# The fold by row blocks around the norm's sums, and weight sums made once and reloaded

### What does this kernel compute?

```python
def _L0_ffn_ref(x, w1, b1, w2, b2):
    h = gelu(einsum('bse,eh->bsh', x, w1) + b1)          # 1024 -> 4096
    return einsum('bsh,he->bse', h, w2) + b2             # 4096 -> 1024

def _L0_attn_ref(T, ...):
    rms = sqrt(mean(T * T) + 1e-6)
    x, z = split((T / rms * norm_scale) @ in_w.T + in_b)
    xc = depthwise_conv3(x) + dw_b
    x_conv = xc @ pw_w.T + pw_b
    y = (ssm(x_conv, f_win, ...) + flip(ssm(flip(x_conv), b_win, ...))) * sigmoid(z)
    return T + y @ out_w.T + out_b                       # ssm: u = x @ win.T, scan over time, @ wout.T

x = T                                                    # [4, 4096, 1024]
x = x + 0.5 * ffn(layernorm(x)); x = x + attn(layernorm(x)); x = x + 0.5 * ffn(layernorm(x))
```

### What was edited?

The fold's outer loop runs over the eight row blocks k of `pw_w`, each with its own semaphore, with all eight outputs open in eight PSUM banks. The first norm's two statistics come between the fold's two stages, and the constant product moves to bank 5. The load of the first activations moves from the ACT queue to the SP queue behind `pw_w`. VectorE evacuates the fold before it makes the norm's sums, and does the rest of the norm before it reads the constant. GpSimd makes the weight sums in pass 0 alone and stores each finished set of seven blocks (128 x 3584 floats instead of the 128 x 2048 that the weights have) to `w_sc`; passes 1 to 7 load these.

```diff
+    ap_wsc = dram("w_sc", [16, 2, 128, WS], "Internal")
...
                 for p in range(2):
                     n = 2 * (s % 2) + p
-                    e.dma_start(out=pv(O_W + n * WS, 2048), in_=src[c, 2 * (t % 2) + p]).then_inc(w_in[n], 16)
+                    if q == 0:
+                        if s >= 2:
+                            e.wait_ge(w_out[n], 16 * (s // 2))
+                        e.dma_start(out=pv(O_W + n * WS, 2048), in_=src[c, 2 * (t % 2) + p]).then_inc(w_in[n], 16)
+                    else:
+                        if s < 18:
+                            e.wait_ge(w_out[n], 16 * 8)
+                        e.dma_start(out=pv(O_W + n * WS, WS), in_=ap_wsc[t, p]).then_inc(w_in[n], 16)
...
             for k in range(DC):
-                e.dma_start(out=pv(P_PW + k * 1024, 1024), in_=ap_pw[k * 128:(k + 1) * 128, :]).then_inc(pw_in, 16)
+                e.dma_start(out=pv(P_PW + k * 1024, 1024), in_=ap_pw[k * 128:(k + 1) * 128, :]).then_inc(pw_in[k], 16)
+            load(0, ap_in)
...
         def _(e):  # gpsimd
-            for n in range(NQ * 32):
+            for n in range(32):
...
                 e.tensor_tensor(out=a(S4), in0=a(A12), in1=a(S2), op=ALU.subtract).then_inc(combined, 1)
+                e.wait_ge(combined, n + 1)
+                e.dma_start(out=ap_wsc[n // 2, n % 2], in_=pv(O_W + (n % 4) * WS, WS)).then_inc(w_out[n % 4], 16)
...
-                    if p == 1:
-                        e.wait_ge(con_ev, 1)
-                    e.wait_ge(*{1: (vt_ev, 6), 6: (vt_ev, 8), 5: (var_ev, 1)}[p])
+                    e.wait_ge(*{1: (vt_ev, 6), 6: (vt_ev, 8), 5: (con_ev, 1)}[p])
...
-            e.wait_ge(pw_in, 16 * 9)
-            for d in range(DC):
-                if d >= 4:
-                    e.wait_ge(fold_ev, d - 3)
-                for k in range(DC):
-                    mm = e.matmul(PS[:, d % 4, :128], pv(P_PW + k * 1024 + d * 128, 128), pv(P_WIN + k * 128, 128),
-                                  start=k == 0, stop=k == DC - 1)
-                mm.then_inc(fold_mm, 1)
+            e.wait_ge(win_in, 16)
+            for k in range(DC):
+                e.wait_ge(pw_in[k], 16)
+                for d in range(DC):
+                    mm = e.matmul(PS[:, d, :128], pv(P_PW + k * 1024 + d * 128, 128), pv(P_WIN + k * 128, 128),
+                                  start=k == 0, stop=k == DC - 1, skip_group_check=True)
+            mm.then_inc(fold_mm, 1)
             e.wait_ge(fold_ev, DC)
+            aux(("mean", 0))
+            aux(("msq", 0))
             e.wait_ge(inx_in, 16 * DC)
...
-            aux(("mean", 0))
-            aux(("msq", 0))
...
-                                e.wait_ge(combined, 2 * s + 2)
+                                e.wait_ge(combined, min(2 * s, 30) + 2)
...
-            e.dma_start(out=pv(O_XB[0], DC * GW).rearrange("p (k t) -> p k t", k=DC),
-                        in_=ap_in[:, 0:GW].rearrange("(k p) t -> p k t", p=128)).then_inc(x_in[0], 16)
...
             squares(0, range(DC))
+            mean_out(0)
             for d in range(DC):
-                e.wait_ge(fold_mm, DC + d + 1)
+                e.wait_ge(fold_mm, d + 2)
                 act(pv(P_VT + d * 384, 384), PS[:, d % 4, :384], AF.Copy).then_inc(vt_ev, 1)
-            mean_out(0)
-            root1(0)
+                if d == 0:
+                    root1(0)
...
-            sums(0, range(DC))
+            e.wait_ge(fold_mm, 1)
             for d in range(DC):
-                e.wait_ge(fold_mm, d + 1)
-                src = PS[:, d % 4, :128]
+                src = PS[:, d, :128]
                 for j in range(3):
                     ts(pv(P_WJ + d * 384 + j * 128, 128), src, sc(SDW + 3 * d + j), 0.0, ALU.mult, ALU.add)
                 ts(pv(P_WT + d * 128, 128), src, 1.0, 0.0, ALU.mult, ALU.add).then_inc(fold_ev, 1)
+            sums(0, range(DC))
...
-            e.wait_ge(fold_mm, 17)
-            ts(sc(SCON, 2), PS[:, 0, :2], 1.0, 0.0, ALU.mult, ALU.add).then_inc(con_ev, 1)
-            tt(sc(SCON + 3), sc(SCON + 1), sc(COL_BBAR), ALU.mult)
             variance(0)
             normalize(0, range(DC))
             combine(O_LNX, O_LNT, 0, half(0), lnt_ok)
             combine(O_LNX, O_LNT, 2, half(0), lnt_ok)
+            e.wait_ge(fold_mm, 10)
+            ts(sc(SCON, 2), PS[:, 5, :2], 1.0, 0.0, ALU.mult, ALU.add).then_inc(con_ev, 1)
+            tt(sc(SCON + 3), sc(SCON + 1), sc(COL_BBAR), ALU.mult)
```

More of the change, by code:

```diff
@@ L148, in build_nc @@
         sem = lambda n: es.enter_context(nc.semaphore(n))
-        small_in, pw_in, inx_in, ones = sem("small_in"), sem("pw_in"), sem("inx_in"), sem("ones")
+        small_in, win_in, inx_in, ones = sem("small_in"), sem("win_in"), sem("inx_in"), sem("ones")
+        pw_in = [sem("pw_in%d" % k) for k in range(DC)]
         x_in = [sem("x_in0"), sem("x_in1")]
         w_in, combined = [sem("w_in%d" % i) for i in range(4)], sem("combined")
+        w_out = [sem("w_out%d" % i) for i in range(4)]
         side_in = [sem("side_in0"), sem("side_in1")]
@@ L322, in _ @@
             e.dma_start(out=pv(P_WIN, 1024).rearrange("p (k n) -> p k n", k=DC),
-                        in_=ap_win.rearrange("(k p) n -> p k n", p=128)).then_inc(pw_in, 16)
+                        in_=ap_win.rearrange("(k p) n -> p k n", p=128)).then_inc(win_in, 16)
             for k in range(DC):
-                e.dma_start(out=pv(P_PW + k * 1024, 1024), in_=ap_pw[k * 128:(k + 1) * 128, :]).then_inc(pw_in, 16)
+                e.dma_start(out=pv(P_PW + k * 1024, 1024), in_=ap_pw[k * 128:(k + 1) * 128, :]).then_inc(pw_in[k], 16)
+            load(0, ap_in)
             for k in range(DC):
@@ L524, in _ @@
                 mm.then_inc(fold_mm, 1)
-            e.wait_ge(vt_ev, 5)
+            e.wait_ge(var_ev, 1)
             e.wait_ge(prm_v, 3)
             for k in range(DC):
-                e.matmul(PS[:, 0, :2], pv(P_WT + k * 128, 128), sc(SRC + 2 * k, 2), start=k == 0, stop=False)
+                e.matmul(PS[:, 5, :2], pv(P_WT + k * 128, 128), sc(SRC + 2 * k, 2), start=k == 0, stop=False)
             for k in range(DC):
-                mm = e.matmul(PS[:, 0, :2], pv(P_WIN + k * 128, 128), sc(SPBZ + 2 * k, 2), start=False, stop=k == DC - 1)
+                mm = e.matmul(PS[:, 5, :2], pv(P_WIN + k * 128, 128), sc(SPBZ + 2 * k, 2), start=False, stop=k == DC - 1)
             mm.then_inc(fold_mm, 1)
-            aux(("mean", 0))
-            aux(("msq", 0))
             for q in range(NQ):
```

### What did one profiled run look like?

The page is one execution under the profiler, slowest core; times in us unless marked ns, Lnnn a source line. Parts: engine busy times, 40 slices in busy tenths (PEclk is TensorE's granted clock), DMA queues, the critical chain, the costliest instruction groups (busy, mean ns, idle before and its releaser), DMA issues.

```text
span 3907.9 us, 44957 instructions; the slowest of 8 cores (3895.2 to 3907.9 us)
## 1 busy us (share of the span) xinstructions
PE 3803.6 (97%) x16704; PEld 3150.7 (81%) x16704; DVE 1497.9 (38%) x1854; ACT 529.9 (14%) x893; POOL 1357.5 (35%) x1029
## 2 busy tenths in 40 slices
PE   6799999999999999999999999999999999999999
PEld 4588878888888888888885588887778877888888
DVE  3422465423453334532342332452234422452222
ACT  1201111021110212100110100110011200111001
POOL 1234443234342343434400044344334333344443
PEclk9899999999999999999999999999999999999999
DMA  4322222232123321232253122224222422213221
GB/s 147 103 86 78 74 87 97 87 118 99 71 97 97 121 87 71 97 93 87 103 161 126 60 87 92 97 87 145 81 76 103 146 81 76 87 72 111 90 90 69
DMA packets 81844, 374.97 MB, mean 96 GB/s; under 512 B 7648, under 2 KB 13920, under 8 KB 48864
## 3 DMA queue, kind: packets, MB, share of 16 engines
q1 hardware_dynamic: 71488, 352.63, 25.8%
q10 hardware_dynamic: 10144, 19.48, 1.5%
HBM read 344.82 MB, written 27.26 MB: 95 GB/s over the span
## 4 chain that ended last, share of the span: by engine, by line
PE 92%; DVE 4%; DVEq 1%; DMA 1%; ACT 1%; issue 1%; SPq 0%; ACTq 0%
PE ps L473 76%; PE ps L435 5%; PE ps L455 5%; DVE pool L744 3%; PE ps L426 2%; DVEq L743 1%; PE ps L522 1%; PE ps L447 1%; DVE pool L752 1%; ACT pool L580 1%; DMA pool<-wz_r 1%; DMA pool<-pw_w 1%; PE ps L513 0%; SPq L325 0%; PE ps L416 0%
## 5 line engine op out<-in xcount | busy, mean ns | idle before, releaser
L473 PE MATMUL ps<-pool 128*128 128x256 f32 (+2 forms) x14336 | 3169.1, 382 | 52.2 <-DVE pool L744 50.5
L473 PEld LDWEIGHTS ps<-pool 128*128 128x128 f32 x14336 | 2707.7, 189 | 514.3 <-issue 80.3
L744 DVE TENSOR_TENSOR pool<-ps,pool 128x512 f32<-128x512 f32 (+2 forms) x924 | 655.4, 709 | 2139.6 <-PE ps L473 1969.3
L395 POOL TENSOR_TENSOR pool<-pool 128x512 f32<-128x512 f32 x256 | 345.0, 1348 | 2436.3 <-DMA pool<-w2s 1287.8
L744 DVE TENSOR_TENSOR pool<-pool 128x528 f32<-128x528 f32 (+2 forms) x692 | 645.4, 933 | 107.7 <-ACT pool L580 47.9
L397 POOL TENSOR_TENSOR pool<-pool 128x512 f32<-128x512 f32 x256 | 339.8, 1327 | 37.0 <-issue 0.9
L400 POOL TENSOR_TENSOR pool<-pool 128x512 f32<-128x512 f32 x256 | 339.2, 1325 | 37.0 <-issue 0.9
L398 POOL TENSOR_TENSOR pool<-pool 128x512 f32<-128x512 f32 x256 | 348.7, 1362 | 0.0
L580 ACT ACTIVATE pool<-pool,smalls_s 128x256 f32<-128x256 f32 (+5 forms) x448 | 243.2, 543 | 294.9 <-DVE pool L744 267.8
L435 PE MATMUL ps<-pool 128*128 128x264 f32 (+2 forms) x1024 | 229.4, 384 | 9.8 <-DMA pool<-wz_r 9.8
L435 PEld LDWEIGHTS ps<-pool 128*128 128x128 f32 x1024 | 197.1, 193 | 38.9 <-issue 10.5
(11 more groups left out here) (35 smaller groups left out, 300.9 us busy)
## 6 DMA issues: line engine op xcount, KB each, us to landing
pool<-w1s SPq DMA_DIRECT2D x128, 1024.0 KB, 6.9
pool<-w2s SPq DMA_DIRECT2D x128, 1024.0 KB, 6.9
pool<-wz_r SPq DMA_DIRECT2D x32, 512.0 KB, 4.7
pool<-ow_r SPq DMA_DIRECT2D x32, 512.0 KB, 3.6
pool<-gate_sc ACTq DMA_DIRECT2D x16, 512.0 KB, 6.8
pool<-x_sc SPq DMA_DIRECT2D x4, 2048.0 KB, 10.4
out_fm<-pool SPq DMA_DIRECT2D x32, 256.0 KB, 8.9
pool<-T_fm SPq DMA_DIRECT2D x3, 2112.0 KB, 11.8
```

The lines of the kernel that those rows point to most:

```text
L395: e.tensor_tensor(out=a(S1), in0=a(A21), in1=a(A22), op=ALU.add)
L473: mm = e.matmul(PS[:, BANK[p] + i, :n], pv(O_W + (2 * (s % 2) + i) * WS + which + k * 128, 128), moving(off_b, off_t, operand, k, n), star ...
L744: return e.tensor_tensor(out=out, in0=a, in1=b, op=op)
```

### How fast was the old version?

| what | value |
|---|---|
| time, median of 3 runs | 3928.87 us (3928.34 to 3935.55) |
| time of the profiled execution | 3909.49 us |
| its span, slowest core | 3907.9 us (all cores 3895.2 to 3907.9) |
| PE busy | 3803.6 us, 97% |
| DVE / ACT / POOL busy | 38% / 14% / 35% |
| DMA | 374.97 MB moved, mean 96 GB/s |
| mean granted TensorE clock of each core | 0.993 to 0.995 of full speed |

### What happened to the run time?

Change in run time: -0.47%.

The changed kernel is a little faster: the ratio of its time to that of before is 0.9953 with a 95% interval of 0.9938 to 0.9968, or 18.5 us (13 to 24 us) of 3928.87 us. The profiled execution after took 3907.57 us, its slowest core 3906.0 us.

What follows compares the result with a forecast made beforehand. TensorE was taken to bound the kernel, hardly resting once the first product starts, so the gain lies in the prologue. Sum: 3928.9 - 31 (prologue) - 3 (weight sums) = 3895 us, range 3880 to 3912.

Steps and rivals of the forecast that it cites:

- 29 to 32 us from the prologue: Before the products: fold by row blocks and hidden norm let the first product start near 98 to 101 us, 29 to 32 us earlier.
- 2 to 5 us behind it: After the first product: less GpSimd traffic may speed VectorE, for which PE waits 22.7 us, and give 2 to 5 us.
- The norm, which stood open between fold and products: Prologue: the second stage's 43.21 us hide the whole norm, whose last 20.57 us stood open before.
- The constant's products: Prologue, just before the first product: 3.5 us added for the constant.
- The larger loads: Passes loading stored sums: a 3.7 MB weight pair takes about 13 to 15 us, hidden in a slot of about 26 us.
- late loads in every pass: Four slots in each of 7 passes: loads 10 us late, about 280 us less 30 saved, near 4180 us; slower: chance 0.06.
- how far the fold's end moves: Prologue: pw_w in by about 22 to 25 us, without the activations ahead of it, and the fold done 2 us later.
- the second stage starting at about 51 us: Prologue: evacuations and sums follow each other to about 51 us, hardly earlier than the 53.25 us of before.
- The chain on VectorE: Prologue, between the fold's stages: evacuations and sums, hidden under the wait before, now in sequence, about 13 and 12 us.
- The norm's two statistics: Prologue, in front of the fold's second stage: the prediction gave them no term of their own.
- That less GpSimd work speeds VectorE: After the first product: GpSimd was not what PE waited for, but less of its traffic may speed VectorE, giving 2 to 5 us.

### Why the gain was smaller than predicted

**The main cause.** The time fell by 18.5 us because the first product starts 19.3 us earlier (110.32 us against 129.62 us), and by almost nothing else. In a profile of the changed kernel in which no core ran the products at a lowered clock for long, the first product came at 109.3 us on the mean of the eight cores, where before had 128.2, and the rest took 3771.7 us, where before had 3773.5. With the fold's part of the change alone the kernel took 3892.13 us where before took 3910.08 us (-18.0), with both parts 3890.85 us (-19.2), on one chip, with every core's mean clock at 0.99 or more. The weight sums, made once, gave TensorE 11 us less waiting for VectorE (8.0 against 19.0 us) and cost it 14.3 us of new waits for GpSimd in pass 0. The forecast was 29 to 32 us from the prologue and 2 to 5 us behind it, 34 us in all. It took the 34 us off 3928.9 us, though the trace that it was read from took 3909.49 us; the change took mostly 3907 to 3913 us beside executions of before at 3928 us and more, and 3888 to 3892 us beside executions of before at 3909 to 3912 us.

**What was right.** The norm, which stood open between fold and products, is hidden: VectorE ends it at 92.7 us (73.66 + 19.05), the second stage of the fold ends at 107.0. The constant's products took 3.5 us, as forecast. The larger loads stay hidden: they land in 11.0 us, and PE never waits for one. The way in which the time would have ended on the other side, late loads in every pass, did not come.

**The step that failed: how far the fold's end moves.** The prediction had the fold done 2 us after the last block of `pw_w` at 22 to 25 us, and the second stage starting at about 51 us. It started at 64.75 us. Three terms were sized too small or left out, and together they make up the 14 us that are missing:

- *The fold's end, 31.3 us, not 24 to 27.* By row blocks the fold can begin with the first block; that came at 15.08 us, after 13 us on its way. From there TensorE needed 16.2 us for its 128 matmuls, without a gap, so its own work and not the last block set the end. Before, the same work took 17.4 us; the forecast had let all but 2 us of it vanish behind the transfers.
- *The chain on VectorE, 29.5 us, not 25.* The evacuations took 13.4 us, as forecast (13). The sums took 15.6 us and not 12, as GpSimd, which makes the first weight sums from 48.6 us on, overlaps them: the four additions before that took 0.71 us each, the five beside GpSimd's first four sums 1.43 us. Before, the sums were made from 19.5 to 30.6 us, while TensorE still waited for `pw_w`; now they stand between the two stages. They could not have stayed under the wait: behind `pw_w`, the first activations landed at 32.9 us (issued at 12.7, 20.2 us on their way), where ScalarE could begin on them at 18.2 us before.
- *The norm's two statistics, 3.7 us, put at nothing.* The change moves them in front of the second stage, and the forecast has no term for them. Some 1.6 us of it is the clock: TensorE rested 29.8 us in front of them; from 56 to 64 us the granted clock is 0.50, which is the lower of the two levels, 1.2 GHz, and the four pairs of products take 3.7 us where they took 2.0 us before, at a granted clock of 1.00.

**The weight sums: right on VectorE, blind on GpSimd.** That less GpSimd work speeds VectorE was right, and sized too small: in the changed kernel VectorE's additions within SBUF take 735 ns where they took 933, and with the fold's change alone, with the sums made in every pass, they still take 937. Missed was the cost of the store to the engine that issues it. With stores, GpSimd stands 5.6 us in each half-slot of pass 0 before its second sum; without them 0.14 us. That it spends this time on preparing the store's transfers is argued, not shown; that the store brings the waits is shown: with stores in pass 0 that nothing ever loads, the kernel with the fold's change alone took 3903.2 us (one execution, on another chip) instead of 3891.6 to 3896.8 us, with 13.7 us of waits for GpSimd, and from the first product on 9 to 12 us longer on the mean of the cores. Loading the sums in the other seven passes gave 10.6 us back, so behind the first product the two parts cancel. Some 2.5 us in front of the first product were luck and no part of the forecast: VectorE's sums for the norm took 15.6 us where they took 18.2 with the fold's change alone, which fits GpSimd standing after its first stores. Moved to pass 1, the same stores left 5.5 us of waits, with GpSimd standing 4.0 us after each, and the kernel took 3888.09 us; why they cost less there stays open.

The Trainium skill, "DMA: Bandwidth & Descriptors", section "SWDGE vs HWDGE vs iDMA", says that descriptors of a DMA issued from GpSimd are computed by GpSimd's own cores, while those of SyncE and ScalarE are generated by hardware. The profile's page agrees in that it counts the 58.72 MB of stores under a queue that it calls software_dynamic, and the 5.6 us behind each store fit it; no run here issued the store from another engine.

**A cause that was considered and fell: the clock.** In the profile of the changed kernel six of eight cores ran from about 122 to 281 us at a granted clock of 0.81, which is 30 us of TensorE's time at most, of which 18 us reached the end (3795.7 against 3777.6 us from core 6's first product on, with and without the stretch). The profile of before shows no such stretch. Read by themselves, the two traces say that the change lost some 18 us to the clock. It did not, so far as runs could show: in a later session, beside the kernel before, the changed kernel ran seven of eight executions without it, 19.2 us below before; and the kernel before showed a lowered mean clock on pairs of cores too, in five of 14 executions, with 18 to 41 us more time. The comparison that gave 18.5 us set executions with the stretch against executions of before at 3928 to 3942 us, some 20 us over its profiled 3909.49; that these had it too fits, but no trace of one was taken. What sets it off stays open. In the first session all eight executions of the changed kernel had a mean clock under 0.99 on four to eight cores. Later, on three chips, such a clock came in none of 16 executions in which the rest in front of the products was missing but pass 0 had no stores, in one of seven with the stores alone, in one of nine with both, and in 11 of 22 of the kernel before. So no feature of the change is shown to bring it, and for the first session no run tells the chip and the day apart from the kernel.

### What carries over to other kernels?

When a loop is turned so that its work can begin with the first block of data, its end is the first block's arrival plus the whole of its own work, or the last block's arrival plus the work on that block, whichever is later; and whatever had been hidden under the old wait comes into the open. Work taken off an idle engine is not a gain, and a store added to it is not free: ask what the issue costs that engine, at the point where its results are needed next. Take the base of a forecast, and the rows that it is worked out from, out of executions of the same kind. Before a lower clock is put down to a change, run both kernels side by side on one chip and look at the clock of every core, not of the slowest alone.

### What did the runs show that was not expected?

A third granted clock stands in the traces beside 1.00 and 0.50: 0.81, level, for 160 us, on cores 0, 1, 4, 5, 6 and 7, and it ended at about 281 us on all of them under unchanged work. The Trainium skill, "TensorE: Matmul & The Clock Gate", "Part 1: The HAM clock gate", tells of a peak-current limit that takes a whole die to 13/16 of the clock (81.2%) and holds it while the load lasts. The level agrees. Here cores 0 and 1 had it while cores 2 and 3 of the same die ran at 1.00, and it ended while the load went on, so on these two points the measurement decides. Through this one and the same kernel differed by some 20 us from one session to another (mostly 3907 to 3913 us with the stretch, 3888 to 3892 us without, for the changed kernel), as much as the whole change is worth.
